# Attention stacks built inside SBUF in 32-row groups, selector products for the router's weights, and VectorE block transposes for the attention output

## The edit

- Q and K are cut into two fp32r pieces (high on ScalarE, low on VectorE) instead of three bf16 pieces by VectorE. 24 transfers inside SBUF build stacks of 32 rows for each of four groups of heads; each of the four parts has a semaphore of its own. The score products run on 32 rows in fp32r; the maxima are two fp32r pieces.
- The zeroing of `q_st` goes from VectorE to GpSimd.
- `back`, `on` and `hT` go; VectorE transposes 32x32 blocks before and after the division, and `att` sums four products with a padded output matrix.
- The roots are split in two fp32r pieces (`rr`), transposed (`rT`), and spread by a product with a constant selector (`choose`).
- All orders of steps are written anew.

```diff
-PIECES = 3
+RG = 4
+HJ = H // RG
+PIECES = 2
+SLOTS = ((0, 0), (0, 1), (1, 0))
+SPARE = len(SLOTS)
 PE_ORDER (start, loop boundary)
-    warm.0@5 warm.1@6 warm.2@6 warm.3@6 zT@4 xs.0@3 qk.0@1 lg.0@5 qk.1@7 u.0.0@3 u.0.1@4 u.0.2@0 u.0.3@1 u.0.4@6
+    warm.0@7 warm.1@3 warm.2@4 warm.3@3 zT@1 xs.0@3 qk.0@2 lg.0@3 u.0.0@0 u.0.1@5 u.0.2@3 u.0.3@6 qk.1@4 y.0.0@5
...
-    y.0.4@5 u.0.14@4 u.0.15@0 y.0.5@2 unit.0@4 unit.1@0 unit.2@6 tick.0@3 unit.3@4 y.0.6@3 unit.4@0 tick.1@2
-    unit.5@4 y.0.7@2 unit.6@0 tick.2@7 unit.7@6 unit.8@2 warm.4@1 rows@0 v@5 xs.1@0 unit.9@6 unit.10@4 lg.1@1
+    u.0.4@3 u.0.5@0 u.0.6@7 u.0.7@3 y.0.1@6 u.0.8@1 u.0.9@7 y.0.2@4 u.0.10@0 unit.0@2 u.0.11@5 y.0.3@7 y.0.4@1
+    unit.1@2 unit.2@4 y.0.5@0 unit.3@2 unit.4@6 u.0.12@1 u.0.13@4 u.0.14@0 u.0.15@1 unit.5@2 unit.6@6 unit.7@4
+    y.0.6@0 y.0.7@2 tick.0@7 tick.1@7 unit.8@6 unit.9@2 rows@5 tick.2@4 warm.4@0 xs.1@5 v@7 lg.1@2 u.1.0@6 u.1.1@2
 DVE_ORDER (loop boundary)
-    ... max.5 share.0.6 share.0.7 max.6 ssq max.7 zs v max.8 split0.1
+    ... max.7 share.0.6 share.0.7 ssq max.8 zs max.9 split0.1
...
 stacks (SyncE)
-            for which, landed in ((0, q_out), (1, k_out)):
-                e.wait_ge(w.parts_ok, which + 1)
-                e.dma_start(scr[which].rearrange("a h r n -> (h r) a n"), parts[:, which, :, :]).then_inc(landed, 16)
...
+            e.wait_ge(w.cut_hi_ok, 2)
+            for j in range(HJ):
+                for high in (True, False):
+                    if j == 0 and not high:
+                        e.wait_ge(w.cut_lo_ok, 2)
+                    for s, low in enumerate(SLOTS):
+                        for which, stack in enumerate((q_st, k_st)):
+                            if low[which] == (not high):
+                                e.dma_start(stack[s:P:SPARE + 1, j, :].bitcast(F32),
+                                            cut[low[which]][32 * j:32 * (j + 1), which, :].bitcast(F32)
+                                            ).then_inc(stacked[j], 16)
 unit (TensorE)
-                    for half in range(2):
-                        rows_ = slice(64 * half, 64 * half + 64)
-                        i = e.matmul(pair[:, half, :], q_st[rows_, j, t * P:(t + 1) * P],
-                                     k_st[rows_, j, :], start=True, stop=True)
+                    a, t, j = n % 2, n // ROUND_UNITS * HT + n // 2 % HT, n % ROUND_UNITS // 4
+                    e.wait_ge(stacked[j], 16 * 2 * len(SLOTS))
+                    for k in range(2):
+                        g = 2 * a + k
+                        rows_ = slice(32 * g, 32 * g + 32)
+                        i = e.matmul(pair[:, k, :], q_st[rows_, j, t * P:(t + 1) * P], k_st[rows_, j, :],
+                                     start=True, stop=True)
 att (TensorE)
-                    e.wait_ge(w.hT_ok, h + 1)
-                    for t in range(HT):
-                        i = e.matmul(bank[:, t * P:(t + 1) * P], hT[:, t * P:(t + 1) * P], wo, start=True, stop=True)
+                    for n in range(GROUPS4):
+                        e.wait_ge(w.on_ok, GROUPS4 * h + n + 1)
+                        for t in range(HT):
+                            i = e.matmul(bank[:, t * P:(t + 1) * P], on[:, n, t * P:(t + 1) * P], wo[:, n, :],
+                                         start=n == t == 0, stop=n == GROUPS4 - 1 and t == HT - 1)
 bc (TensorE)
-                        for t in tiles(h):
-                            i = e.matmul(bank[:, k * HS + t % HT * P:k * HS + (t % HT + 1) * P],
-                                         root[:, t, 2 * n + k:2 * n + k + 1].to_broadcast([P, P]), ident,
-                                         start=True, stop=True)
+                        i = e.matmul(bank[:, k * HS:(k + 1) * HS], choose[:, (2 * n + k) * P:(2 * n + k + 1) * P],
+                                     root_f[:, span(h)], start=True, stop=True)
 cut (ScalarE, then VectorE)
+                if kind == "cut":
+                    e.wait_ge(w.qk_ps, h + 1)
+                    e.copy(cut[0][:, h, :], bank_of("qk", h)).then_inc(w.cut_hi_ok, 1)
-                    cut(h, bank_of("qk", h))
+                    e.wait_ge(w.cut_hi_ok, h + 1)
+                    tt(cut[1][:, h, :], bank_of("qk", h), cut[0][:, h, :].bitcast(F32), ALU.subtract).then_inc(w.cut_lo_ok, 1)
 o, norm, rr (VectorE)
-                    e.tensor_copy(o_sb[:, n % 2, :], bank_of("pv", NT * n)[:, 0:HS]).then_inc(w.o_ok, 1)
+                    e.transpose(o_sb[:, n % 2, :], bank_of("pv", NT * n)[:, 0:HS]).then_inc(w.o_ok, 1)
...
+                    parts = o_sb[:, n % 2, :].rearrange("p (b k) -> p b k", k=32)
+                    link(e.reciprocal(oden[:, :, :], parts[:, :, HD:HD + 1]))
+                    link(tt(parts[:, :, 0:HD], parts[:, :, 0:HD], oden[:, :, :].to_broadcast([P, HS // 32, HD]), ALU.mult))
+                    e.transpose(on[:, n % GROUPS4, :], o_sb[:, n % 2, :]).then_inc(w.on_ok, 1)
+                if kind == "rr":
+                    e.wait_ge(w.root_ok, h + 1)
+                    link(e.tensor_copy(root_r[:, ht, 0:E1], root[:, ht, :]))
+                    tt(root_r[:, ht, E1:2 * E1], root[:, ht, :], root_r[:, ht, 0:E1].bitcast(F32), ALU.subtract
+                       ).then_inc(w.rr_ok, 1)
```

More of the change, by code:

```diff
@@ L92 @@
 """
 ACT_ORDER = """
[L95 to L103, removed]
+    w1hi.0 nT xT.0 w1hi.1 silu.0.0 tanh.0 silu.0.1 silu.0.2 silu.0.3 cut.0 cut.1 silu.0.4 silu.0.5 silu.0.6 silu.0.7
@@ new lines @@
+    wy.0.0 silu.0.8 silu.0.9 silu.0.10 v_hi silu.0.11 wy.0.1 wy.0.2 wy.0.3 wy.0.4 wy.0.5 silu.0.12 silu.0.13
+    silu.0.14 silu.0.15 sin rows xT.1 tanh.1 silu.1.0 silu.1.1 silu.1.2 silu.1.3 silu.1.4 silu.1.5 wy.1.0 silu.1.6
+    wy.1.1 silu.1.7 silu.1.8 silu.1.9 wy.1.2 wy.1.3 silu.1.10 wy.1.4 silu.1.11 silu.1.12 silu.1.13 silu.1.14
+    silu.1.15 wy.1.5 exp.0 exp.1 exp.2 exp.3 exp.4 exp.5 exp.6 exp.7 exp.8 exp.9 exp.10 exp.11 exp.12 exp.13 exp.14
+    exp.15 gate.0 exp.16 exp.17 exp.18 exp.19 exp.20 exp.21 yT.0 exp.22 tg.0 exp.23 exp.24 exp.25 exp.26 exp.27
@@ L104 @@
+    exp.28 exp.29 exp.30 exp.31 root.0 sqrt.0 rT.0 bc.0.0 bc.0.1 bc.0.2 yT.1 square.0.0 square.0.1 bc.0.3 tg.1
+    square.0.2 turns.0 root.1 rT.1 square.0.3 bc.1.0 bc.1.1 bc.1.2 bc.1.3 sqrt.1 square.1.0 square.1.1 square.1.2
+    square.1.3 turns.1 squares.0 mix.0 mix.1 squares.1 gelu.0 gelu.1 gT.0 gT.1
 """
 DVE_ORDER = """
-    w1lo.0 split0.0 cut.0 w1lo.1 cut.1 route_a.0 route_b.0 trig max.0 max.1 max.2 max.3 max.4 max.5 share.0.6
-    share.0.7 max.6 ssq max.7 zs v max.8 split0.1 max.9 max.10 route_a.1 route_b.1 max.11 max.12 max.13 max.14
@@ L114 @@
-    mem.1 var.0 mix.0 ga.0 var.1 ga.1 mix.1 out.0 out.1
+    w1lo.0 split0.0 route_a.0 w1lo.1 route_b.0 cut.0 cut.1 trig max.0 max.1 max.2 max.3 max.4 max.5 max.6 max.7
+    share.0.6 share.0.7 ssq max.8 zs max.9 split0.1 route_a.1 v route_b.1 max.10 max.11 max.12 max.13 max.14 max.15
+    neg.0 max.16 max.17 mpt.0 max.18 max.19 max.20 max.21 max.22 max.23 max.24 v_lo max.25 max.26 max.27 share.1.6
+    max.28 max.29 share.1.7 max.30 max.31 neg.1 o.0 mpt.1 norm.0 o.1 norm.1 w1g o.2 norm.2 o.3 norm.3 gate.0 x1.0
@@ L251, in build @@
         squares = sb("squares", [P, 2, S])
+        cut = (scan.bitcast(F32R), squares.bitcast(F32R))
         w2_flat = w2_sb[:, :, :].rearrange("p c d -> p (c d)")
@@ L265, in build @@
         sums = fr[:, 2, :].rearrange("p (a g) -> p a g", a=2)
-        scr = [nc.dram_tensor(f"scr_{n}", [PIECES, 2, HD * HJ, S], BF16).ap() for n in "qk"]
-        scr_m = nc.dram_tensor("scr_m", [HALVES, PIECES * H, HS], BF16).ap()
+        scr_m = nc.dram_tensor("scr_m", [HALVES, PIECES * H, HS], F32).ap()
         ps = psum("ps", [P, BANKS, S])
@@ L278, in build @@
         w1_in, v1_in, w2_in, v2_in = sem("w1_in"), sem("v1_in"), sem("w2_in"), sem("v2_in")
-        q_out, k_out, stacked, stored = sem("q_out"), sem("k_out"), sem("stacked"), sem("stored")
+        stored = sem("stored")
+        stacked = tuple(sem(f"stacked_{j}") for j in range(HJ))
         m_out = (sem("m_out_0"), sem("m_out_1"))
@@ L337, in _ @@
                 e.dma_start(dst, src).then_inc(done, 16)
-            for which, landed in ((0, q_out), (1, k_out)):
-                e.wait_ge(w.parts_ok, which + 1)
-                e.dma_start(scr[which].rearrange("a h r n -> (h r) a n"), parts[:, which, :, :]).then_inc(landed, 16)
[L343 to L346, removed]
-                for half in range(2):
[L348 to L354, removed]
+            e.wait_ge(w.q_zero, 1)
@@ L357, in _ @@
             for h in range(HALVES):
                 e.wait_ge(w.mpt_ok, h + 1)
-                e.dma_start(scr_m[h], mpt[:, h, :]).then_inc(m_out[h], 16)
+                e.dma_start(scr_m[h], mpt[:, h, :].bitcast(F32)).then_inc(m_out[h], 16)
                 e.wait_ge(m_out[h], 16)
-                src = scr_m[h].rearrange("(p h j) n -> h p j n", p=PIECES, h=2)
-                for half in range(2):
-                    at = 64 * half + ROWS
```

(56 more changed lines are left out.)

168 lines of the change are left out of this document (72 added, 96 removed).

## What the kernel has to compute

```python
xn = layernorm(x)
# attention: 16 heads of width 8
Q, K, V = (einsum('bsd,hdk->hbsk', xn, W) for W in (W_query, W_key, W_val))
attn = softmax(einsum('hbqk,hbnk->hbqn', Q, K) / sqrt(8))
s = einsum('hbqv,hve->bqe', einsum('hbqn,hbnv->hbqv', attn, V), W_out)
# gate: two loops of 8 experts (4 groups of 2, the best of each of 2 groups)
z = xn
for _ in range(2):
    zn = rmsnorm(z, norm_w)
    combine = combine_weights(zn, w_macro, w_micro)          # [T, 8]
    h = silu(einsum('td,efd->tef', zn, w1))                  # f = 256
    z = z + einsum('ted,te->td', einsum('tef,edf->ted', h, w2), combine)
x = x + s * silu(z)

xn = layernorm(x)
# holographic memory: tanh magnitudes, phases, running sums over tokens,
# layernorm of 4 x 128 features, MLP with gelu
s = phase_memory(xn)
# gate: router with sigmoid, 2 of 8 experts of width 128
y = einsum('etw,ewd->etd', square(relu(einsum('td,edw->etw', xn, W1e))), W2e)
x = x + s * silu(einsum('etd,te->td', y, cw))
```

## Where the time went without the edit

| | before |
|---|---|
| median of 3 runs | 167.6 us (167.43 to 185.64) |
| profiled execution | 167.57 us |
| its span, slowest core | 165.8 us |
| spans of all cores | 163.4 to 165.8 us |
| TensorE busy | 154.0 us, 93% |
| VectorE busy | 127.0 us, 77% |
| ScalarE busy | 99.1 us, 60% |
| GpSimd busy | 51.2 us, 31% |
| chain that ended last | TensorE 59%, VectorE 25%, issue 6%, ScalarE 5% |

### One profiled run, no edit

The page is one execution under the profiler, slowest core; times in us unless marked ns, Lnnn a source line. Parts: engine busy times, 40 slices in busy tenths (PEclk is TensorE's granted clock), DMA queues, the critical chain, the costliest instruction groups (busy, mean ns, idle before and its releaser), DMA issues.

```text
span 165.8 us, 3169 instructions; the slowest of 8 cores (163.4 to 165.8 us)
## 1 busy us (share of the span) xinstructions
PE 154.0 (93%) x1174; PEld 110.4 (67%) x1174; DVE 127.0 (77%) x315; ACT 99.1 (60%) x177; POOL 51.2 (31%) x58
## 2 busy tenths in 40 slices
PE   6749999999998999999999999998989999999992
PEld 2227789996555686876587343445439899997871
DVE  5669959922999999999996781545999999699424
ACT  3123467759100375537478999987982795993550
POOL 4450002869994003328030000004800480302210
PEclk9995699999999999999999999999999999999999
DMA  4999855400000000000000000000000000000002
GB/s 134 233 275 316 308 158 140 164 22 2 0 0 4 0 0 0 4 11 1 0 4 0 2 10 6 0 4 2 4 2 0 4 0 0 2 4 0 0 0 63
DMA packets 3565, 7.79 MB, mean 47 GB/s; under 512 B 349, under 2 KB 2462, under 8 KB 3230
## 3 DMA queue, kind: packets, MB, share of 16 engines
q1 hardware_dynamic: 3550, 7.59, 15.2%
HBM read 6.49 MB, written 1.10 MB: 46 GB/s over the span
## 4 chain that ended last, share of the span: by engine, by line
PE 59%; DVE 25%; issue 6%; ACT 5%; DMA 2%; POOL 2%; DVEq 0%; ACTq 0%; POOLq 0%
PE ps L502 17%; PE ps L390 6%; PE ps L394 5%; PE ps L391 5%; PE ps L518 5%; PE ps L568 4%; PE ps L559 3%; ACT probs L751 2%; DMA x_in_sb<-in_x 2%; DVE inv L1198 2%; DVE fr L1133 2%; DVE z L1053 2%; PE ps L476 2%; PE ps L384 2%; DVE scan L1193 1%
## 5 line engine op out<-in xcount | busy, mean ns | idle before, releaser
L1024 DVE TENSOR_REDUCE smax<-ps 128x2 f32<-128x1024 f32 x32 | 37.5, 1218 | 7.6 <-PE ps L518 7.4
L502 PEld LDWEIGHTS ps<-w_sb,hid 128*128 128x128 f32 x256 | 30.4, 192 | 2.7 <-issue 1.3
L502 PE MATMUL ps<-w_sb,hid 128*128 128x128 f32 x256 | 31.7, 278 | 0.0
L751 ACT ACTIVATE probs<-ps 128x1024 f32<-128x1024 f32 x32 | 30.5, 1035 | 2.0 <-PE ps L559 1.8
L854 POOL TENSOR_TENSOR z<-z,part_y 128x512 f32<-128x512 f32 x12 | 16.9, 1412 | 45.2 <-ACT part_y L725 44.9
L710 ACT ACTIVATE hid<-ps 128x512 f32<-128x512 f32 x32 | 19.0, 602 | 16.2 <-PE ps L394 15.0
L725 ACT ACTIVATE part_y<-ps,cw 128x128 f32<-128x128 f32 x48 | 13.7, 372 | 8.3 <-PE ps L502 7.6
L568 PE MATMUL ps<-probs,v_aug 128*32 128x256 f32 x256 | 17.3, 386 | 0.3 <-ACT probs L751 0.3
L390 PE MATMUL ps<-x_hi,w_hi 128*128 128x512 f32 x32 | 15.3, 478 | 0.1
L394 PE MATMUL ps<-x_lo,w_hi 128*128 128x512 f32 x32 | 13.2, 412 | 0.0
L391 PE MATMUL ps<-x_hi,w_lo 128*128 128x512 f32 x32 | 13.1, 410 | 0.0
(11 more groups left out here) (238 smaller groups left out, 283.2 us busy)
## 6 DMA issues: line engine op xcount, KB each, us to landing
w_sb<-in_w SPq DMA_DIRECT2D x1, 1024.0 KB, 12.5
c_second<-in_second SPq DMA_DIRECT2D x1, 836.0 KB
probs<-in_w SPq DMA_DIRECT2D x1, 768.0 KB, 9.8
probs<-in_v SPq DMA_DIRECT2D x1, 512.0 KB, 14.1
v_sb<-in_v SPq DMA_DIRECT2D x1, 512.0 KB, 14.9
c_third<-in_third SPq DMA_DIRECT2D x1, 390.0 KB, 6.9
scr_q<-work SPq DMA_DIRECT2D x1, 384.0 KB, 5.2
scr_k<-work SPq DMA_DIRECT2D x1, 384.0 KB, 2.9
```

Source lines behind the costliest of these rows:

```text
L502: i = e.matmul(bank[:, t * P:(t + 1) * P], hid[:, m % RING, t * P:(t + 1) * P], w2_sb[:, m, :], start=c == 0, stop=c == 1)
L751: a(probs[:, v % PROBS].rearrange("p (u c) n -> p u (c n)", u=2), pair_of("s", v), ACT.Exp, scale=float(HD) ** -0.5).then_inc(w.p_ok, 1)
L1024: e.tensor_reduce(smax[:, t, j:j + HJ + 1:HJ], pair_of("unit", n), AX.X, ALU.max).then_inc(w.max_ok, 1)
```

## Forecast, written ahead of the run

It took TensorE to set the pace until about 90 us, then ScalarE's exponentials, with TensorE and VectorE both nearly full late. Gains of 1 + 2 + 1 + 1.5 = 5.5 us gave 162.0 us, range 158 to 167.5.

## On the chip

New time over old: 0.9714, so faster.

| | before | after |
|---|---|---|
| median, us | 167.64 | 163.19 (162.31 to 163.67) |
| ratio | | 0.9714, 95% interval 0.9668 to 0.9759 |
| profiled execution, us | 167.57 | 162.31 |
| its span, slowest core, us | 165.8 | 160.5 |
| a core at full clock, us | 163.4 | 157.1 |

The ratio leaves out executions in which the cores of one die ran over 1% longer at a lower granted clock, or which were over 1.5% above the fastest. The profile page after, core 6: the granted clock of TensorE in 40 slices, and the second pass's score products.

A forecast was written before the change was run, and what follows sets the result against it.

The forecast's parts named there:

- The second key product: Front, TensorE: no longer standing before the first expert product, where it took 1.90 us at half clock; 1 us gained.
- Two fillers from before the last expert to behind it: Front, TensorE, first loop of experts: two filler products of about 1 us each move behind the last expert; 2 us gained.
- one maximum off the chain: Between the two loops of experts: one row maximum of 1.14 us leaves the chain; 1 us gained.
- the front: The stretch up to the exponentials: gains of 1, 2 and 1 us from key product, fillers and row maximum.
- The stacks land sooner: Front: stacks without the DRAM trip and a shorter cut fill VectorE's early idle time; TensorE full, so nothing counted.
- Score products unchanged: Score products on TensorE, bf16 on 64 rows to fp32r on 32: a pair stays near 0.25 us; no change.
- the feared case: Score products: if fp32r products on different 32-row groups do not overlap, about 13 us more, 10 on the path: 172 us.
- Exponentials, 0: ScalarE's row of exponentials: the transposes that go leave TensorE, not ScalarE; about 0 gained.
- End, 1.5 us by the selector: End: 64 broadcasts of 8.0 us become 16 products of 2 us plus transposes, 5.5 us off TensorE; 1.5 us counted.
- The extra VectorE passes: End: splits of the roots and another copy-sized pass per group give VectorE about 2 us more.

## Looking back

### Why the prediction's total held though half of its steps did not

The main cause of the step from 167.64 to 163.19 us is the end of the first loop of experts, which comes 3 us earlier on both engines that meet there. VectorE works off row maxima of the scores inside the loop, where it had idle time: the first begins at 27.59 instead of 37.88 us on cores at full clock, and the shares that close the loop, the outputs of its last two experts, are added from 41.70 instead of 44.67. TensorE no longer has two fillers (products whose result nothing uses), 2.1 us, ahead of the last expert. Loop two starts at 49.77 instead of 53.61 us. With only the order of this stretch put back in the new kernel, it starts at 53.73, and the span at full clock goes from 157.1 to 161.6 us. The second cause is the selector: with only the identity broadcasts put back the kernel took 166.21 us, at full clock 158.8 instead of 157.1, and the tail behind the exponentials 44.0 instead of 41.99. With both put back, a core at full clock takes 164.0 us against 163.4 before: by themselves the other parts bring nothing. (The kernel as a whole took 171.78 us then, against 168.26, as a core with a granted clock of 0.957 set its time; why the clock was lower stays open.)

- **The second key product, 1 us, by moving it behind the first experts' products.** The step failed. The product itself became cheaper where it stands now, 0.86 instead of 1.90 us on a core with an early half clock, but put back in front it left 162.73 us, ratio 0.9712 against 0.9714: nothing. At full clock loop two starts at 49.79 us with it in front and at 49.77 with it moved: TensorE does the same work there in another order.
- **Two fillers from before the last expert to behind it, 2 us, and one maximum off the chain, 1 us.** The sizes were right: the fillers measure 2.1 us on TensorE, and from the first share to loop two 8.94 us became 8.07. What was missing is the condition for the fillers to count. Before, VectorE was done with its six unbroken maxima (6.88 us) at 44.67, hardly ahead of TensorE's last expert at 45.3, and it added the shares straight behind them. So taking 2 us off TensorE alone would have left the boundary with VectorE. That is read from the timeline and was not tried by itself: in the old kernel with the front reordered a seventh maximum was put ahead of the shares too, and its score product stood behind the last expert. There, on a core where TensorE had not waited for the stacks, the last expert ended 1.6 us sooner, the first share was added 0.6 us later and loop two started 0.2 us sooner than on an old core at the same clock; the kernel took 170.22 us against 167.52.
- **"The stacks land sooner", which "fills VectorE's early idle time, but TensorE is then full, so I count nothing more".** This is the step that failed in the front. The earlier stacks were priced at nothing because TensorE was full; but the maxima done early are what lets the shares start 3 us sooner, and by the timeline the fillers' 2 us count only with them. A full engine can't do more, yet it can do another engine's input earlier. There was room: with the maxima late again in the new kernel VectorE stood idle for 10.91 us ahead of them, in the old one for 4.10. It took both an order that asks early and stacks that are there. The old kernel uses its stacks as one whole; with its front reordered, seven of eight cores waited for them, up to 4.42 us, and the first score product ran at 35.3 to 38.8 us, where the new kernel has it at 27.0 to 30.5 without such a wait. Sent through DRAM the new stacks still gave 163.40 us, though cores at full clock took 158.4 to 158.9 us instead of 156.8 and 157.0. So the path inside SBUF is worth about 1.6 us there, but it is not the main thing that made the stacks early. Which of the rest does it, the separate semaphores, two pieces for three, or the cut shared by two engines, was not tried, and neither were early maxima with the fillers left in place.
- **Score products unchanged.** Right for the first pass, where four took 0.44 us at their shortest on the chain and four in bf16 0.54. Not quite for the second: eight took 0.47 to 0.67 us on the chain before and 0.67 to 0.70 after, and their busy time rose from 10.4 to 13.6 us. It stayed hidden, since an exponential takes 1.03 us. So the feared case, products on 32-row groups that don't overlap, and 172 us with it, did not come. (It counted 64 pairs; there are 32 of 512 columns and 64 of 256.) A weight load of 32 rows in fp32r takes 183 ns where one of 64 rows in bf16 took 94; whether that is what lengthens the second pass was not isolated. The Trainium skill, page "TensorE: Matmul & The Clock Gate", section "LDWEIGHTS (loading the stationary operand)", says that columns and not rows set a load's time; the trace agrees, since 128-row loads of 128 columns in fp32 take 192 ns. The Trainium skill, same page, section "Weight-path perf modes — Fast Weight Load (FWL) and DoubleRow", gives about twice the speed, as measured, for loads of 128 weights in types other than fp32; bf16's 94 ns against 192 for fp32 agrees, and fp32r, at 183, loads here as fp32 does.
- **Exponentials, 0.** The term measured 1.2 us: 34.84 to 33.63. It is there with the front undone (33.63), with the selector undone (33.61) and with both undone (33.62), and not with the output path alone in the old kernel (34.9). So it comes from what is left, the new stacks with their products or the order of that stretch; which one was not isolated. In the row ScalarE's waits for TensorE fall from 2.9 to 1.8 us in sum, and a copy of 0.37 us for the transposed output leaves it, so it is not only TensorE that the transposes leave. Most of it is paid for ahead of the row: there ScalarE now waits 1.8 us for the first scores of the second pass, where it had none to wait for, and 0.81 us of loop two's earlier start are lost.
- **End, 1.5 us by the selector.** The mechanism was right, and 2.06 us measured. The broadcasts went from 8.0 to 2.9 us rather than 2, and ScalarE's three copies behind them run without gaps. The extra VectorE passes were rightly named but too small at about 2 us: the output path takes 10.4 us of VectorE where it took 6.7. On TensorE the output products, which grew from 1.4 to 4.4 us, eat most of the 3.8 us of transposes that left; the sum has no term for them. The output path alone in the old kernel, in an order written by hand, cost 1.1% (169.45 us against 168.26). From the last exponential to the second half's `x`, the sum with the attention's output, it is 2.99 us instead of 5.40, but that brings nothing to the end: with the identity broadcasts put back, and this shorter way kept, the tail was as long as before, 44.0 us against 44.05.

The total of 5.5 us, 162 us, met 5.3 us on the slowest core, 6.3 at full clock and 4.45 in the medians. At full clock the front gave 3.03 up to the first exponential where 4 was counted, the exponentials 1.2 where none was, and the tail 2.06 where 1.5 was. That these differences nearly cancel is luck: 1 us was counted for a move that brought nothing, and the earlier maxima, which carry the front, were priced at nothing. The versions with parts put back have orders written by hand, so the costs of undoing are upper bounds of what the parts are worth.

### What to carry to other kernels

Where two engines reach a boundary together, look at both before counting what one of them saves: look for the idle time of the other, and whether the full engine can make its input earlier, which costs no work. An order that starts a consumer early is worth something only if the data is there by then, and if no input of the consumer stands behind the work that it was to overtake. Work taken from one full engine and put on another full one need not be a gain, so cost the receiving side first, and the products that grow with it.

### What the runs showed of the hardware

- Cores of one execution differ in granted clock: in the new kernel it was 0.50 from 13 to 19 us on the slowest core and 1.00 on another, both busy in TensorE for all of it. Spans within the profiled executions differ by 2.4 us before and 3.4 after (157.1 to 160.5), as much as most terms above: compare cores at equal clock.
- With a wait in the middle the granted clock fell. In the old kernel with the front reordered TensorE stood for 4.42 us, from 34.4 to 38.8, and the clock was 0.50 from 37 to 43 us. In the new one with the pieces sent through DRAM it stood for 1.77 us, up to 29.2, and the clock was 0.50 from 30 to 33 us. Both cores had been at full clock when the wait began.
- The 24 transfers inside SBUF, 64 KB to 32 partitions each, cost SyncE's queue 0.59 us apiece to issue, 15.7 us from the first to the last, and landed 2.1 us after issue (medians). The DMA engines were busy for 0.30 of the stretch from 20 to 30 us, and the issues follow each other without a gap, so it is the issuing that spaces them.
- A 32x32 block transpose of 128 x 256 values on VectorE took 436 ns from PSUM and 446 ns within SBUF, hardly more than the plain copy from PSUM of 420 ns.
